# Score pairs set between the q and k products of chunks four to seven, and thirteen unused products behind each routing

## The chip, the core and the metric

The kernel runs on one core of one Trainium2 chip. The metric is the device time of one execution in microseconds (us), the median of three runs. TensorE (PE) has two clock levels, 1.2 and 2.4 GHz; the profile gives the granted clock of a stretch as a share of the upper level, 0.50 or 1.00.

## The reference, cut to what matters

The input is 4 batches of 1024 tokens with 128 features. Three blocks follow one another, each with a layer norm ahead of it and a sum with its input behind it:

```
x = x + 0.5 * ffn(layernorm(x))      # 8 experts, one per token, hidden 512
x = x + attention(layernorm(x))      # 16 heads of 8, causal, q/k/v with low-rank parts
x = x + 0.5 * ffn(layernorm(x))      # the same expert weights again

# ffn: the expert of a token is the argmax of its gate logits
logits = (x @ wg_red.T) @ wg_unit.T
e = argmax(softmax(logits)); s = max(softmax(logits))
out = s * (gelu(x @ w1[e] + b1[e]) @ w2[e] + b2[e])

# attention, per head
att = where(causal, q @ k.T / sqrt(8), -inf); y = softmax(att) @ v
```

## The kernel before

Each engine has its own program, written out in order, and waits on counters (semaphores) that other engines raise.

**A feed-forward block.** `route` on VectorE (DVE) and `gate` on PE sort the 4096 tokens by expert into 32 tiles of 128. `gate` ends with 32 small products (L1356) that turn 0/1 matrices into the list of tokens; DVE sums them to `token` (L1198) and goes on to the table `etab` of which expert each of the 39 visits uses (L1214). GpSimd (POOL) then fetches the tiles by indirect DMA (L1042) and PE starts `experts`: for each visit a transposition of the tile (L1374, `xt`), four "up" products (L1382), a gelu on ScalarE (ACT, L1289), and four "down" products (L1394) with a bias product (L1396). Between its last L1356 and its first L1374 PE's program has only waits: for `etab_done` and for the first tile, `slot_in`.

**The attention's start.** 4096 tokens go through in 8 chunks of 512, n = 0 to 7. For each, PE makes the values (`value(n)`, L743) and the q and k products (`project(n)`, L750, banks 2 and 3, one each, w = 0 and 1). DVE adds the bias to the values (`take_value`, L615). For each w ACT writes the bf16 high part (L558), DVE subtracts it (`qk_rest`, L624, the "rest"), ACT casts the rest (L561), POOL makes the third part (L492), and SyncE (SP) stores the parts to DRAM (L437, L440). A bank is free for the next chunk when its rest is taken. After chunks 0 and 1 SP reads the first quad of heads back as stacked operands `q_stk` and `k_stk` (L448, L450, semaphore `stack_in`), 16 transfers.

**The maxima.** A softmax needs its row maxima first. For each of the 8 quads of a batch and pairs of heads there are 18 "pairs" k of score products: `pair_scores` on PE (`max_scores`, L784, and for a pair on the diagonal four mask products of 64 rows and 64 columns ahead of it, L778) writes two banks of a ring of three, and `pair_maxima` on DVE (L657) reduces one bank after the other. The second bank of a pair and the first of the next can't be had before the first reduce of the pair is done, so PE waits for DVE and DVE for PE. The 18 pairs of the first quad run within chunks 4 to 7, dealt out as 4, 5, 4 and 5; nine of the second quad follow (`EARLY`). DVE joins the quad's maxima (L629), PE turns them (L761), DVE negates them (L637), POOL splits them, and SP passes them through DRAM into the stacks (`pass_maxima`, L458 and L462) before the first scores for the exponentials (L808) can start. From there on scores, exponentials (ACT, L577), masks (POOL, L537), weighted sums (L827) and maxima run in a fixed plan until the last quad.

Of the kernel before, what the change touches and what calls it, by code (L numbers as in the profile page):

```python
# [17 lines left out]
P = 128  # L18
ALU = mybir.AluOpType
# [8 lines left out]
NORM_EPS = 1e-4  # L28
LORA_SCALE = 0.5
BRANCH = 0.5  # L30
LOWEST = -3.0e38
HEADS = 16
G4 = 4
# [7 lines left out]
PARTS_RING = 3  # L41
# [6 lines left out]
def macaron_kernel(nc, x, w_attn, b_attn, la_attn, lb_attn, w_proj, b_proj, la_proj, lb_proj,  # L48
                   wg_red, wg, w1, b1, w2, b2, out):
    B, T, C = x.shape  # L50
# [3 lines left out]
    E, _, F = w1.shape  # L54
# [11 lines left out]
    CW = 512  # L66
# [16 lines left out]
    PAIRS = 2 * len(MAX_BANKS)  # L83
# [82 lines left out]
    with ExitStack() as ctx:  # L166
# [252 lines left out]

        PV_BANK = 4  # L420

        def stored(eng, n):

            for b in range(min(n, PARTS_RING)):
                for w in range(2):
                    eng.wait_ge(qk_out[b][w], (n - b + PARTS_RING - 1) // PARTS_RING * OUT_RUN[w])
# [189 lines left out]
                            bv_all[:].unsqueeze(1).broadcast_to([P, G4, C]), ALU.add).then_inc(v_got, 1)  # L616

        def attention_dve(v, moments, normalise):
            def qk_rest(n):
                for w in range(2):  # L620
                    v.wait_ge(hi_got, n * 2 + (w + 1))
                    if n > 0:
                        v.wait_ge(parts_done, n * 2 + (w - 1))
                    v.scalar_tensor_tensor(out=rf[:, w, :], in0=ps[:, 2 + w, :], scalar=b_qkv[:, w:w + 1], in1=parts[:, n % PARTS_RING, w, 0, :],  # L624
                                           op0=ALU.add, op1=ALU.subtract).then_inc(rest_got, 1)

            def join_maxima(b, q):
                v.wait_ge(ring_free, item("pair", b, q, 2 * PAIRS - 1) + 1)
# [30 lines left out]
            def maxima(b, q, k):  # L659

                if k == TURN_AT and real(b * QUADS + q - 1):
                    negate_maxima(b, q - 1)
                if real(b * QUADS + q):
                    pair_maxima(b, q, k)
                    if k == PAIRS - 1:
                        join_maxima(b, q)
# [16 lines left out]
                    normalise(1, g - 1)  # L683
            v.memset(mxb[:], LOWEST).then_inc(mx_clear, 1)
            v.wait_ge(mx_clear, 1)
            share = [k * PAIRS // (NQK // 2) for k in range(NQK // 2 + 1)]
            for n in range(NQK):
                if n in (NCH, 2 * NCH):
                    normalise(1, n // NCH + 1)
                take_value(v, n)  # L690
                qk_rest(n)
                if n >= NQK // 2:
                    for k in range(share[n - NQK // 2], share[n - NQK // 2 + 1]):
                        maxima(0, 0, k)
            for k in range(EARLY):
                maxima(0, 1, k)

# [35 lines left out]
        def attention_pe(pe):  # L733
# [9 lines left out]
                    mm = pe.matmul(ps[:, PV_BANK, a * C:(a + 1) * C], zT[:, t * P:(t + 1) * P], w_all[:, 2 * C:3 * C], start=True, stop=True)  # L743
                mm.then_inc(v_mul, 1)

            def project(n):
                for w in range(2):
                    if n > 0:
                        pe.wait_ge(rest_got, n * 2 + (w - 1))
                    pe.matmul(ps[:, 2 + w, :], w_all[:, w * C:(w + 1) * C], zT[:, n * CW:(n + 1) * CW], start=True, stop=True).then_inc(qk_put, 1)  # L750

            def ring_wait(kind, b, q, n):

# [86 lines left out]
                mm.then_inc(ring_put, 1)  # L840


            share = [k * PAIRS // (NQK // 2) for k in range(NQK // 2 + 1)]
            tr = transposes(pe, 1)
            for n in range(NQK):
                if n % NCH == 0:
                    for _ in range(NCH):
                        next(tr)
                pe.wait_ge(zt_got, NG + n + 1)
                value(n)  # L850
                project(n)
                if n >= NQK // 2:
                    for k in range(share[n - NQK // 2], share[n - NQK // 2 + 1]):
                        max_scores(0, 0, k)
            pe.wait_ge(rest_got, 2 * NQK)
            for k in range(EARLY):
                max_scores(0, 1, k)
# [457 lines left out]
        @block.tensor  # L1315
        def _(pe):
            def prepare():
                pe.wait_ge(consts, CONSTS)
                pe.wait_ge(gate_sub, 1)
                pe.transpose(ps[0:GD, 2, 0:E], wg_unit[:], ident[0:E, 0:E]).then_inc(wprep_pe, 1)  # L1320
                pe.wait_ge(wprep_got, 1)
                pe.matmul(ps[:, 2, 0:E], wgred_in[:], wgT[:], start=True, stop=True).then_inc(wprep_pe, 1)
                pe.wait_ge(wprep_got, 2)
                pe.wait_ge(bias_i, 2 * DMA)
                pe.transpose(ps[:, 2, 0:E * FK], b1_in[:], ident[0:E * FK, 0:E * FK]).then_inc(wprep_pe, 1)
                pe.wait_ge(wprep_got, 3)

            def gate(f, n):
                def quarters(g):
                    pe.wait_ge(zt_got, NG * n + g + 1)  # L1330
                    for q in range(G4):
                        t = G4 * g + q
                        mm = pe.matmul(ps[GQ * q:GQ * (q + 1), 4 + g % 2, 0:P], wgate[:], zT[:, t * P:(t + 1) * P], start=True, stop=True)
                    mm.then_inc(logit_mul, 1)

                def by_token(g):
                    pe.wait_ge(logit_got, NG * f + g + 1)
                    at = g % (NG // 2) * P
                    return pe.transpose(ps[:, 6 + g // (NG // 2), at:at + P], lgT[:, g % 2, :], ident[:])

                for g in transposes(pe, n):
                    if g >= 1:
                        quarters(g - 1)
                    if g >= 2:
                        by_token(g - 2)
                quarters(NG - 1)
                by_token(NG - 2)
                by_token(NG - 1).then_inc(logits_done, 1)
                pe.wait_ge(onehot_done, f + 1)
                oh = onehot[:].rearrange("p a e -> p e a")  # L1350
                pe.matmul(ps[:, 6, 0:NT * E], before[:], oh, start=True, stop=True)
                pe.matmul(ps[:, 6, NT * E:2 * NT * E], ones_bf[:], oh, start=True, stop=True).then_inc(counted, 1)
                pe.wait_ge(tiles_hot, f + 1)
                for a in range(NT):
                    pe.wait_ge(slots_hot, f * NT + a + 1)
                    mm = pe.matmul(ps[:, 4, 0:2 * NT], slot_hot[:, a, :], tile_val[:, a, :, :].rearrange("p v c -> p (v c)"),  # L1356
                                   start=(a == 0), stop=(a == NT - 1))
                mm.then_inc(tokens_put, 1)

            def experts(f):  # L1360
                base = f * NV
                pe.wait_ge(etab_done, f + 1)
                if f == 0:
                    pe.wait_ge(w2_in, DMA)
                    pe.wait_ge(bias_back, DMA)

                expert = {}

                def step(s):
                    if s < NT:  # L1370
                        pe.wait_ge(slot_in[s % RING], landed(f, s))
                        if s >= 2:
                            pe.wait_ge(xt_got, f * NT + s - 1)
                        pe.transpose(ps[:, s % 2, 0:P], xin[:, s, 0:C], ident[:]).then_inc(xt_put, 1)  # L1374
                    n = s - 1
                    if 0 <= n < NV:
                        pe.wait_ge(w1_got, base + n + 1)
                        pe.wait_ge(xt_got, f * NT + min(n, NT - 1) + 1)
                        if n >= 2:
                            pe.wait_ge(gelu_done, base + n - 1)  # L1380
                        for k in range(FK):
                            mm = pe.matmul(ps[:, 2 + n % 2, k * P:(k + 1) * P], w1_now[:, n % 2, k * P:(k + 1) * P],  # L1382
                                           zT[:, bass.ds((n - expert[n]) * P, P)], start=True, stop=True)
                        mm.then_inc(up_done, 1)
                    if s < NV:
                        expert[s] = expert_of(pe, s)
                    u = s - 2
                    if u >= 0:
                        e = expert.pop(u)
                        pe.wait_ge(gelu_done, base + u + 1)  # L1390
                        if u >= 2:
                            pe.wait_ge(y_got, base + u - 1)
                        for k in range(FK):
                            pe.matmul(ps[:, 6 + u % 2, 0:C], hT[:, u % 2, k, :], w2_sb[:, bass.ds(e, 1), k, :].rearrange("p e c -> p (e c)"),  # L1394
                                      start=(k == 0), stop=False)
                        pe.matmul(ps[:, 6 + u % 2, 0:C], ones_bf[:], b2_rows[:, bass.ds(e * C, C)], start=False, stop=True).then_inc(down_done, 1)  # L1396

                visits(step)

            prepare()  # L1400
            gate(0, 0)
            experts(0)
            attention_pe_weights(pe)
            attention_pe(pe)
            gate(1, 2)
            experts(1)

# [24 lines left out]
```

## Time and profile before

| | |
|---|---|
| median of 3 runs | 768.69 us (768.25 to 768.77) |
| the profiled execution, its own time | 767.49 us |
| its span, first to last instruction | 765.8 us |
| TensorE busy | 643.8 us, 84% |
| VectorE busy | 555.0 us, 72% |
| ScalarE busy | 464.2 us, 61% |
| GpSimd busy | 311.9 us, 41% |
| mean granted TensorE clock | 0.925 |

The span is the time between the first and the last instruction of the profiled execution; 1.7 us of its own time lie around it. Busy shares are averages over stages with different limits, so the parts below read single stages.

### The profile page before, as it was taken

How to read it: one execution, taken by the hardware profiler on the slowest of the kernel's cores; microseconds unless marked ns; L12 is line 12 of the kernel's file. 1: busy time of each engine (PE TensorE's matmuls, PEld its weight loads, DVE VectorE, ACT ScalarE, POOL GpSimd, SP SyncE). 2: the span in 40 equal slices, each digit the busy share in tenths (PEclk: the TensorE clock that was granted, in tenths of full speed). 3: DMA queues.
4: the chain of work that ended last, by engine and by line, in shares of the span. 5: the costliest groups of instructions: out<-in, count | busy, mean ns of one | idle time of the engine just before them, and what ended most of it. 6: DMA issues, size and time to landing. Idle time of an engine off the chain costs nothing.

```text
span 765.8 us, 21075 instructions
## 1 busy us (share of the span) xinstructions
PE 643.8 (84%) x7426; PEld 372.5 (49%) x7426; DVE 555.0 (72%) x1306; ACT 464.2 (61%) x862; POOL 311.9 (41%) x525
## 2 busy tenths in 40 slices
PE   2569998376649999999999999999999887479996
PEld 1259998242313443344334433343334336269996
DVE  6654443777778999999999999999999109554442
ACT  3415554372317778777877787777787774415553
POOL 5047775342212342234222432244223313057775
PEclk9859999686858999999999999999999999769999
DMA  9853311968320111012101110111010003233311
GB/s 290 217 132 104 90 54 39 227 197 289 126 87 1 52 54 39 17 51 53 44 13 51 53 52 4 51 54 51 13 43 5 5 2 111 79 98 105 86 52 40
DMA packets 61618, 59.94 MB, mean 78 GB/s; under 512 B 9242, under 2 KB 49034, under 8 KB 61517
## 3 DMA queue, kind: packets, MB, share of 16 engines
q1 hardware_dynamic: 56396, 45.74, 20.9%
q0 software_dynamic: 5120, 12.85, 5.8%
q8 instruction: 64, 1.05, 0.6%
q14 instruction: 38, 0.30, 0.1%
HBM read 34.74 MB, written 23.73 MB: 76 GB/s over the span
## 4 chain that ended last, share of the span: by engine, by line
PE 60%; DVE 24%; ACT 4%; issue 4%; DMA 3%; POOL 3%; POOLq 0%; SPq 0%; DVEq 0%; ACTq 0%
DVE mxb L657 15%; PE ps L827 13%; PE ps L1382 10%; PE ps L1394 9%; PE ps L784 9%; PE ps L808 6%; PE ps L778 2%; PE ps L837 2%; DVE stats L1113 2%; PE ps L750 2%; ACT arena L577 2%; POOL arena L537 1%; PE ps L1356 1%; PE ps L743 1%; PE ps L1374 1%
## 5 line engine op out<-in xcount | busy, mean ns | idle before, releaser
L657 DVE TENSOR_REDUCE mxb<-ps 128x4 f32<-128x512 f32 x576 | 357.6, 683 | 24.9 <-PE ps L784 20.4
L577 ACT ACTIVATE arena<-ps 128x1024 f32<-128x1024 f32 (+3 forms) x384 | 297.3, 815 | 89.8 <-PE ps L808 84.8
L827 PE MATMUL ps<-arena 128*32 128x256 f32 (+3 forms) x3072 | 183.5, 336 | 5.0 <-POOL arena L537 3.9
L1289 ACT ACTIVATE arena<-ps,arena 128x128 f32<-128x128 f32 x312 | 89.2, 369 | 104.5 <-PE ps L1382 104.5
L537 POOL TENSOR_SCALAR_AFFINE_SELECT arena<-arena 128x256 f32<-128x256 f32 x256 | 101.7, 407 | 119.6 <-ACT arena L577 117.0
L784 PE MATMUL ps<-arena 56*128 56x128 bf16 (+2 forms) x1280 | 116.8, 270 | 22.4 <-DVE mxb L657 18.6
L808 PE MATMUL ps<-arena 59*128 59x512 bf16 (+3 forms) x768 | 121.3, 330 | 5.9 <-ACT arena L577 3.7
L827 PEld LDWEIGHTS ps<-arena 128*32 128x32 f32 x3072 | 67.3, 108 | 83.1 <-issue 69.1
L784 PEld LDWEIGHTS ps<-arena 56*128 56x128 bf16 x1280 | 43.7, 95 | 100.6 <-DVE mxb L657 78.7
L1042 POOL DMA_INDIRECT arena<-rows_d,token x64 | 65.2, 1019 | 66.4 <-DVE token L1198 47.5
L1244 DVE SCALAR_TENSOR_TENSOR arena<-ps,arena 128x128 f32 (+1 forms) x78 | 27.4, 351 | 87.8 <-PE ps L1396 87.8
L1382 PE MATMUL ps<-zT,arena 128*128 (+1 forms) x624 | 87.1, 285 | 0.1
L1394 PE MATMUL ps<-w_sb,arena 128*128 (+1 forms) x624 | 83.8, 278 | 0.6 <-ACT arena L1289 0.6
L1382 PEld LDWEIGHTS ps<-zT,arena 128*128 128x128 f32 x624 | 79.5, 199 | 0.6 <-issue 0.4
L1394 PEld LDWEIGHTS ps<-w_sb,arena 128*128 128x128 f32 x624 | 76.9, 194 | 1.1 <-ACT arena L1289 1.0
L511 POOL CAST nm_parts<-nm 32x128 bf16<-32x128 f32 x16 | 4.5, 282 | 154.5 <-DVE nm L637 154.5
L808 PEld LDWEIGHTS ps<-arena 59*128 59x128 bf16 x768 | 36.6, 94 | 51.8 <-issue 24.9
L1230 DVE COPY arena<-w_sb 128x516 f32 (+1 forms) x78 | 33.4, 428 | 7.8 <-ACT arena L1289 5.2
L922 ACT ACTIVATE z_sb<-x_sb,shift,rstd 128x128 f32<-128x128 f32 x48 | 19.8, 484 | 31.0 <-DVE shift L1133 31.0
L1048 POOL DMA_INDIRECT x_d<-arena,token x32 | 31.8, 993 | 13.9 <-DVE arena L1244 7.8
L778 PE MATMUL ps<-mask_row,mask_one 64*64 64x512 bf16 x256 | 27.2, 413 | 11.7 <-DVE mxb L657 10.2
L1032 POOL TENSOR_TENSOR rstd<-lnw,minus_half 128x8 f32<-128x8 f32 x12 | 20.7, 1722 | 39.8 <-DVE lnw L1126 39.8
(153 smaller groups left out, 578.2 us busy)
## 6 DMA issues: line engine op xcount, KB each, us to landing
arena<-k_d SPq DMA_DIRECT2D x32, 224.0 KB
arena<-q_d SPq DMA_DIRECT2D x224, 32.0 KB
k_d<-arena SPq DMA_DIRECT2D x16, 384.0 KB, 3.8
rows_d<-z_sb SPq DMA_DIRECT2D x8, 544.0 KB, 5.6
q_d<-arena SPq DMA_DIRECT2D x8, 384.0 KB, 3.7
x_sb<-in_L_attn_x_dram SPq DMA_DIRECT2D x4, 512.0 KB, 5.9
w_sb<-in_L_ffn_w_dram SPq DMA_DIRECT2D x1, 2048.0 KB, 8.9
rows_d<-in_L_attn_x_dram SPq DMA_DIRECT2D x1, 2048.0 KB, 21.1
```

What stands on the lines that cost most here:

```text
L537: pool.affine_select(out=tri, in_=tri, compare_op=ALU.is_ge, fill=0.0, base=0, pattern=[[0, 2], [1, P]], channel_multiplier=-1).then_inc(c ...
L577: act.activation(prob[:, t % PRING, g, :, 0:n], ps[:, 2 * g:2 * g + 2, 0:n], ACT.Exp, scale=SCALE).then_inc(exp_done[g], 1)
L657: v.tensor_reduce(outs, ins, AX_X, ALU.max).then_inc(ring_free, 1)
L778: pe.matmul(ps[queries, banks[hh], :].rearrange("p (a k) -> p a k", k=P), mask_one[rows, part, queries], mask_row[rows, part:part + 1, :]. ...
L784: mm = pe.matmul(ps[:, banks[hh], at:at + n * P], q_stk[rows, q % QUADS, pr, i * P:(i + 1) * P], k_stk[rows, q % QUADS, pr, j * P:(j + n) ...
L808: mm = pe.matmul(ps[:, 2 * g + hh, 0:n], k_stk[rows, r, g, j * P:(j + 1) * P], q_stk[rows, r, g, (c + 1) * CW - n:(c + 1) * CW], start=Tru ...
L827: mm = pe.matmul(ps[32 * h:32 * h + 32, PV_BANK, CW - n + lo:CW - n + hi], v_aug[:, r, j, h, :], prob[:, t % PRING, h // 2, h % 2, lo:hi], ...
L1042: pool.indirect_dma_start(out=xin[:, s, :], out_offset=None, in_=rows_d, in_offset=bass.IndirectOffsetOnAxis(ap=token[:, s:s + 1].bitcast( ...
L1230: v.tensor_copy(w1_now[:, s % 2, :], w1_sb[:, bass.ds(expert[s], 1), :].rearrange("p e f -> p (e f)")).then_inc(w1_got, 1)
L1289: gelu = act.activation(hT[:, n % 2, k, :], ps[:, 2 + n % 2, k * P:(k + 1) * P], ACT.Gelu, bias=w1_now[:, n % 2, F + k:F + k + 1])
L1382: mm = pe.matmul(ps[:, 2 + n % 2, k * P:(k + 1) * P], w1_now[:, n % 2, k * P:(k + 1) * P], zT[:, bass.ds((n - expert[n]) * P, P)], start=T ...
L1394: pe.matmul(ps[:, 6 + u % 2, 0:C], hT[:, u % 2, k, :], w2_sb[:, bass.ds(e, 1), k, :].rearrange("p e c -> p (e c)"), start=(k == 0), stop=F ...
```

## The change

Two edits. In chunks 4 to 7 the pairs no longer stand behind both q and k products: the first pair stands between the values and the q product, the second between the q and the k product, the rest behind. On DVE two pairs are reduced before the q rest, one between the q and the k rest, and what is left after it. The function `leading(n)` deals out the same 4, 5, 4 and 5 pairs as before. Behind the last L1356 of each routing PE makes 13 products of a 128x128 matrix of ones with 512 columns of ones into bank 5, which nobody reads; they wait for nothing and nothing waits for them.

```diff
+STAY_BUSY = 13
...
+        def leading(n):
+            m = n - NQK // 2
+            return range(m * PAIRS // (NQK // 2), (m + 1) * PAIRS // (NQK // 2)) if m >= 0 else ()
...
-            def qk_rest(n):
-                for w in range(2):
-                    v.wait_ge(hi_got, n * 2 + (w + 1))
+            def qk_rest(n, w):
+                v.wait_ge(hi_got, n * 2 + (w + 1))
...
                 take_value(v, n)
-                qk_rest(n)
-                if n >= NQK // 2:
-                    for k in range(share[n - NQK // 2], share[n - NQK // 2 + 1]):
-                        maxima(0, 0, k)
+                lead = leading(n)
+                for k in lead[0:2]:
+                    maxima(0, 0, k)
+                qk_rest(n, 0)
+                for k in lead[2:3]:
+                    maxima(0, 0, k)
+                qk_rest(n, 1)
+                for k in lead[3:]:
+                    maxima(0, 0, k)
...
                 value(n)
-                project(n)
-                if n >= NQK // 2:
-                    for k in range(share[n - NQK // 2], share[n - NQK // 2 + 1]):
+                lead = leading(n)
+                for w in range(2):
+                    for k in lead[w:w + 1]:
                         max_scores(0, 0, k)
+                    project(n, w)
+                for k in lead[2:]:
+                    max_scores(0, 0, k)
...
                 mm.then_inc(tokens_put, 1)
+                for _ in range(STAY_BUSY):
+                    pe.matmul(ps[:, 5, :].rearrange("p (a k) -> p a k", k=P), ones_bf[:], ones_bf[:].unsqueeze(1).broadcast_to([P, G4, P]),
+                              start=True, stop=True)
```

Line numbers move by 5 to 13 with the change. On PE the place in chunks 4 and 5 reads as follows before (w_all 128x128 and 128x512 are the values and the q and k products, mask_row the masks, arena the pairs' score products):

```order
L743 MATMUL ps<-w_all,zT 128x128 x4
L750 MATMUL ps<-zT,w_all 128x512 x2
L778 MATMUL ps<-mask_row,mask_one 64x512 x4
L784 MATMUL ps<-arena 128x128 x8
L784 MATMUL ps<-arena 128x256 x4
L784 MATMUL ps<-arena 128x512 x4
L743 MATMUL ps<-w_all,zT 128x128 x4
L750 MATMUL ps<-zT,w_all 128x512 x2
L784 MATMUL ps<-arena 128x256 x4
```

and with the change:

```order
L752 MATMUL ps<-w_all,zT 128x128 x4
L786 MATMUL ps<-mask_row,mask_one 64x512 x4
L792 MATMUL ps<-arena 128x128 x8
L758 MATMUL ps<-zT,w_all 128x512
L792 MATMUL ps<-arena 128x256 x4
L758 MATMUL ps<-zT,w_all 128x512
L792 MATMUL ps<-arena 128x512 x4
L752 MATMUL ps<-w_all,zT 128x128 x4
L792 MATMUL ps<-arena 128x256 x4
L758 MATMUL ps<-zT,w_all 128x512
```

The first pair of chunk 4, and with it PE's wait for the first quad's stacks, now stands ahead of both products of that chunk. On DVE chunk 4 reads before (v_all is `take_value`, b_qkv the rests, mxb the reduces):

```order
L615 TENSOR_TENSOR v_all<-ps,bv_all 128x512
L624 SCALAR_TENSOR_TENSOR arena<-ps,b_qkv,arena 128x512 x2
L657 TENSOR_REDUCE mxb<-ps 128x4 x2
L657 TENSOR_REDUCE mxb<-ps 128x2x2 x2
L657 TENSOR_REDUCE mxb<-ps 128x4 x4
```

and with the change:

```order
L621 TENSOR_TENSOR v_all<-ps,bv_all 128x512
L662 TENSOR_REDUCE mxb<-ps 128x4 x2
L662 TENSOR_REDUCE mxb<-ps 128x2x2 x2
L629 SCALAR_TENSOR_TENSOR arena<-ps,b_qkv,arena 128x512
L662 TENSOR_REDUCE mxb<-ps 128x4 x2
L629 SCALAR_TENSOR_TENSOR arena<-ps,b_qkv,arena 128x512
L662 TENSOR_REDUCE mxb<-ps 128x4 x2
```

Four reduces moved ahead of the first rest and six ahead of the second; the number of instructions is the same. Behind a routing PE's program with the change reads (before, the row with x13 is missing):

```order
L1366 MATMUL ps<-arena 128x64 x32
L1370 MATMUL ps<-ones_bf 128x512 x13
L1387 MATMUL ps<-ident,arena 128x128
L325 TENSOR_LOAD etab
L325 ISA x2
```

The 13 unused products stand between the last product of the routing and the first transposition of a gathered tile, ahead of PE's waits for the table and the tile.

## Rows read from the trace of the kernel before

**Rows 1.** The page: busy time by engine, and the granted clock in 40 slices.

```profile
PE 643.8 (84%) x7426; PEld 372.5 (49%) x7426; DVE 555.0 (72%) x1306; ACT 464.2 (61%) x862; POOL 311.9 (41%) x525
...
PEclk9859999686858999999999999999999999769999
```

**Rows 2.** Windows behind both routings: us, busy PE, PEld, DVE, ACT, POOL, PEclk, DMA.

```profile
44.50:50.30 5.80, 0.01 (x1) 0.00 (x0) 2.38 (x10) 0.00 (x0) 3.70 (x4) 0.50 0.28 70
50.30:56.70 6.40, 5.89 (x27) 5.63 (x28) 1.59 (x5) 2.29 (x8) 4.88 (x6) 0.50 0.40 107
56.70:60.70 4.00, 4.00 (x38) 3.97 (x38) 1.91 (x6) 1.83 (x7) 3.09 (x4) 1.00 0.36 101
675.40:679.60 4.20, 0.01 (x1) 0.00 (x0) 2.38 (x10) 0.00 (x0) 2.48 (x3) 0.50 0.12 32
679.60:684.70 5.10, 4.33 (x19) 4.07 (x20) 1.38 (x5) 1.14 (x4) 3.88 (x5) 0.50 0.41 109
```

**Rows 3.** In order of time behind both routings: start, us, [idle before <-releaser].

```profile
50.38 0.45 PE L1374 MATMUL ps<-ident,arena 128*128 128x128 f32 x1 [5.87 <-DMA arena<-rows_d,token]
51.26 0.47 PE L1374 MATMUL ps<-ident,arena 128*128 128x128 f32 x1 [0.43 <-issue]
...
53.48 1.14 ACT L1289 ACTIVATE arena<-ps,arena 128x128 f32<-128x128 f32 x4 [21.49 <-PE ps L1382]
...
56.78 0.22 PE L1396 MATMUL ps<-b_rows,ones_bf 128*128 128x128 bf16 x1
56.84 0.29 PE L1374 MATMUL ps<-ident,arena 128*128 128x128 f32 x1
56.96 1.06 PE L1382 MATMUL ps<-zT,arena 128*128 x8
...
679.67 0.45 PE L1374 MATMUL ps<-ident,arena 128*128 128x128 f32 x1 [4.26 <-DMA arena<-rows_d,token]
680.81 0.47 PE L1374 MATMUL ps<-ident,arena 128*128 128x128 f32 x1 [0.69 <-DMA arena<-rows_d,token]
681.08 1.91 PE L1382 MATMUL ps<-zT,arena 128*128 128x128 f32 x8
...
685.67 0.28 PE L1374 MATMUL ps<-ident,arena 128*128 128x128 f32 x1
```

**Rows 4.** Windows of chunks 4 to 7 and of the nine early pairs.

```profile
169.98:213.38 43.40, 27.95 (x156) 13.35 (x154) 31.43 (x50) 11.62 (x19) 9.41 (x9) 0.74 0.63 208
213.38:227.30 13.92, 6.94 (x47) 1.79 (x43) 11.78 (x20) 0.74 (x1) 2.96 (x6) 0.50 0.23 58
```

**Rows 5.** DVE in order of time, chunks 4 to 7.

```profile
171.96 0.75 DVE L624 SCALAR_TENSOR_TENSOR arena<-ps,b_qkv,arena 128x512 f32<-128x512 f32 x1 [1.30 <-ACT arena L558]
...
174.31 5.25 DVE L657 TENSOR_REDUCE mxb<-ps 128x4 f32<-128x512 f32 x8
180.28 0.69 DVE L615 TENSOR_TENSOR v_all<-ps,bv_all 128x512 f32<-128x512 f32 x1 [0.72 <-PE ps L743]
...
209.06 3.87 DVE L657 TENSOR_REDUCE mxb<-ps 128x4 f32<-128x512 f32 x6 [0.23 <-PE ps L784]
```

**Rows 6.** PE's weight loads and products where chunk 4 meets the stacks.

```profile
172.85 0.11 PEld L778 LDWEIGHTS ps<-mask_row,mask_one 64*64 64x64 bf16 x4 [1.52 <-DMA arena<-q_d]
...
169.31 3.58 PE L750 MATMUL ps<-zT,w_all 128*128 128x512 f32 x4
```

**Rows 7.** PE at 0.50: a pair on the diagonal, and scores of 512 columns.

```profile
186.74 0.64 PE L778 MATMUL ps<-mask_row,mask_one 64*64 64x512 bf16 x4 [0.80 <-DVE mxb L657]
187.31 0.61 PE L784 MATMUL ps<-arena 56*128 56x128 bf16 x8
...
225.75 1.06 PE L808 MATMUL ps<-arena 59*128 59x512 bf16 x4
```

**Rows 8.** SP's queue: the last stores of parts and the passing of maxima.

```profile
208.60 1.91 SPq L440 DMA_DIRECT2D k_d<-arena  x3
220.32 1.58 SPq L462 DMA_DIRECT2D arena<-nm_d  x2
```

More of the change, by code:

```diff
@@ L618, in attention_dve @@
         def attention_dve(v, moments, normalise):
-            def qk_rest(n):
-                for w in range(2):
-                    v.wait_ge(hi_got, n * 2 + (w + 1))
[L622 to L625, printed above, removed]
+            def qk_rest(n, w):
+                v.wait_ge(hi_got, n * 2 + (w + 1))
+                if n > 0:
+                    v.wait_ge(parts_done, n * 2 + (w - 1))
+                v.scalar_tensor_tensor(out=rf[:, w, :], in0=ps[:, 2 + w, :], scalar=b_qkv[:, w:w + 1], in1=parts[:, n % PARTS_RING, w, 0, :],
+                                       op0=ALU.add, op1=ALU.subtract).then_inc(rest_got, 1)
             def join_maxima(b, q):
@@ L685, in attention_dve @@
             v.wait_ge(mx_clear, 1)
-            share = [k * PAIRS // (NQK // 2) for k in range(NQK // 2 + 1)]
             for n in range(NQK):
@@ L744, in value, with project @@
                 mm.then_inc(v_mul, 1)
[L746 to L750, printed above, removed]
+            def project(n, w):
+                if n > 0:
+                    pe.wait_ge(rest_got, n * 2 + (w - 1))
+                pe.matmul(ps[:, 2 + w, :], w_all[:, w * C:(w + 1) * C], zT[:, n * CW:(n + 1) * CW], start=True, stop=True).then_inc(qk_put, 1)
             def ring_wait(kind, b, q, n):
@@ L840, in turn_out @@
                 mm.then_inc(ring_put, 1)
-            share = [k * PAIRS // (NQK // 2) for k in range(NQK // 2 + 1)]
             tr = transposes(pe, 1)
```

## The prediction

> **What bounds the kernel now.** I read the page first. PE is the busiest engine, and its granted clock is at the upper level in most slices, but four places dip: behind the first routing (slices 2 and 3), in the attention's start (slices 8 to 13), and around the second routing [rows 1]. The change touches exactly such places, so I read windows and rows there. Behind both routings PE does nothing for 5.8 and 4.2 us at a clock of 0.50, and then makes the first visits at 0.50 too: 5.89 us of work in the stretch 50.3 to 56.7, and 4.33 in 679.6 to 684.7. Only then is 1.00 granted [rows 2]. The first transposition waits for the gathered tile (DMA), not for PE [rows 3].
>
> In chunks 4 to 7 no engine is full. DVE works 31.43 of the 43.40 us between its values of chunk 4 (169.98) and the joined maxima (213.38), so it stands 11.97 [rows 4]. Its waits are of two kinds. It waits for ACT's high part ahead of the rests, 1.30 the first time, and for PE at the handover to the next chunk and inside pairs, 0.72 and 0.23 [rows 5]. Eleven such waits, the first and the last of them shown, make 11.1; 0.85 are small gaps between instructions. There is work for DVE in that time, but its reduces stand behind the rests, and PE's pairs behind its two products.
>
> **The unused products.** They add 26 products, 13 at each routing. The rows have no bf16 product of 128 rows with 512 columns, so I bound one at clock 0.50. Below: four score products of 512 columns, two side by side, took 1.06, or 0.27 each [rows 7]. Above: four fp32 passes of 512 columns took 3.58, or 0.90 each [rows 6]. I take 0.48, from the nearest row in kind: a bf16 product of 128 columns began 0.06 ahead of its successor at 1.00 [rows 3], so 0.24 for 512 columns at 1.00 and twice that at 0.50. Thirteen would be 6.2 us at 0.50. They do the work that raises the clock: in the second block 1.00 came 3.6 us after dense work began (681.08 to 684.70), in the first 5.4 us after the second transposition (51.26 to 56.70) [rows 2, 3]. In 3.6 us 7.5 products are done and 5.5 are left at 0.24; in 5.4 us 11.2 and 1.8. So the products take 3.6 + 1.3 = 4.9 us or 5.4 + 0.4 = 5.8 us. From 44.5 they end at 49.4 to 50.3, and the first tile comes at 50.38, so they are hidden. From 675.4 they end at 680.3 to 681.2; the first transposition could start at 679.67, but the second waits for its own tile to 680.81 [rows 3], so the path moves by 0 to 0.5 us.
>
> The Trainium skill, "TensorE: Matmul & The Clock Gate", section "Back-to-back issue gap", gives 512 columns divided by 1.2 GHz, 0.43 us; by that estimate 13 take 5.5 us at the lower level and the sum would be the same within 0.3 us. No row here shows it.
>
> What they give is the first visits at 1.00. First block: second transposition at 51.26, up products 0.12 behind it and 1.06 long (56.84, 56.96), to 52.4; gelu 1.14 and 0.05 to be noticed, to 53.6; down products, as long as the up ones, to 54.7, where the fourth transposition starts. It started at 56.84, so 2.1 us. Second block: the same from 680.81 gives 684.3 for 685.67, so 1.4, less the 0 to 0.5 above: 1.1 [rows 3]. From there a visit takes what it took before. Sum **3.2 us**; bounds 0 (the clock does not hold) and 3.5.
>
> **The joined pairs.** No instruction is added. PE's first pair of chunk 4 now stands ahead of both products of the chunk, and with it the wait for the first quad's stacks. Before, that wait ended at 172.85, just as the k product ended (169.31 + 3.58), so it cost nothing [rows 6]. The transfers were issued behind chunk 1 and come no earlier with the change. Now both products and all later PE work queue behind that wait, and PE stands for some 3.3 us; who waits behind it is ACT, then DVE's rests. This is the price of the edit.
>
> What DVE does instead: the first pair (diagonal, clock 0.50) needs 0.57 for the masks and 0.61 for its scores [rows 7], so the first reduce starts at 172.85 + 1.22 = 174.07, about where it did (174.31). What is left for DVE is 31.43 less its values of 0.69, 30.7 us; with the 0.85 of gaps and no wait it would end at 205.7 instead of 213.38: 7.7 us at most [rows 4, 5]. Now the waits that stay. In chunk 4 the second pair comes behind the q product (half of 3.58): 174.0 + 1.8 + 0.6 = 176.4, and a pair's two reduces take 1.31 (5.25 for eight), to 175.4: wait 1.0. At a handover DVE waited 0.72 at clock 0.50; at 1.00 the four value products are half as long and end before the reduces do. I take half of it three times, 1.1. The waits ahead of a rest are gone, since ACT's 0.7 us runs under 2.6 us of reduces. So the end is at 205.7 + 2.1 = 207.8, a gain of **5.6 us**. Bounds: 1.0 in every chunk and 0.72 three times, 6.2 of waits, leaves 1.5; only the 1.0 of chunk 4 leaves 6.7.
>
> What is late next: the rests of chunk 7 now follow three pairs (3.9 us), so the last stores (issued to 210.5) move forward by some 1.7 us only while the maxima move by 5.6. SP must have stored all before it passes the maxima, which it read back from 220.32 [rows 8]; of the 9.8 us between them 5.9 stay. The nine early pairs go on as before, 13.9 us in which PE and DVE alternate [rows 4], and the first scores at 225.75 [rows 7] follow PE's own order. Behind that the plan is unchanged, so I expect the shift to travel to the end.
>
> **Sum.** 3.2 + 5.6 = 8.8 us. The profiled execution took 767.49, so its like would take 758.7; it lies 1.2 below the median of the runs, so I forecast 768.69 - 8.8 = **759.9 us**.
>
> **Rivals.**
> 1. *The clock falls again, or rises too late.* Between the end of the products and the visits PE still waits for tiles and has gaps of 0.4 to 0.7 us [rows 3]. If 1.00 is lost there, the 3.2 us are gone and the second block may pay 0.5 to 1: 763.1 to 764. For it: PE granted 0.50 after each idle stretch [rows 2]. Against it: the idle stretch left is about 1 us, not 5. The Trainium skill, "TensorE: Matmul & The Clock Gate", section "HAM oscillation — how this bites in real kernels", tells of bursts shorter than the waits between them that start throttled each time; by that rule this rival would hold, and the trace agrees so far as that it shows both late rises.
> 2. *The stack wait eats the join.* PE's lost 3.3 us is not made up, DVE waits behind every product, and only 1.5 us is left: 768.69 - 1.5 - 3.2 = 764.0. For it: PE was working, 27.95 us of 43.40, at a clock of 0.74 on average. Against it: that leaves PE 15 us of room [rows 4].
> 3. *Better than forecast.* DVE waits only in chunk 4 and the clock holds: 6.7 + 3.5 gives 758.5. If the early pairs also ran at DVE's own 11.78 us instead of 13.92 [rows 4], 2.1 more, 756.4.
> 4. *Nothing to be measured.* Rivals 1 and 2 together: 768.69 - 1.5, and up to 1 back for the second block, 767.2 to 768.2.
> 5. *Slower.* The unused products, by themselves, are too long. At 0.90 each (the fp32 row) thirteen take 11.7 us at 0.50 if the clock doesn't rise for them: they end 5.8 us behind the first tile of block one and 7.4 behind that of block two. Less the 3.5 of the clock and the 5.6 of the join that is 4.1 slower, 772.8. It decides from 26 d = 5.9 + 4.2 + 9.1, d = 0.74 us for a product. Against it: they are bf16 and the nearest row says 0.48.
>
> **How the numbers follow.** The forecast has 0.55, with a range of its own of 757.5 to 762.5 (the join between 2 and 6.7, the clock between 2 and 3.5). Rival 1 has 0.18, rival 2 0.11, rival 3 0.06, rival 4 0.05, rival 5 0.05. Range for 8 in 10: 756.8 to 764.6, which holds the forecast, rival 3 and most of rivals 1 and 2. This kernel's measurement can tell about 0.2%, 1.5 us, from no change: faster by more than that 0.90, within it 0.05, slower 0.05.
>
> **What would show it.** Right: 13 products on PE behind each L1356 row, the first visits' up products at 1.06 instead of 1.9 for eight, PEclk 1.00 in the stretch behind 50.4 and soon behind 679.7; the masks of chunk 4 still starting at about 172.8 (less the first block's shift) with PE idle ahead of them; no more waits for ACT ahead of DVE's rests; L629 some 7.7 us earlier in the span (2.1 from the first block, 5.6 from the join), with the early pairs still 13.9. Wrong: a wait for the stacks much longer than 3.3, waits for PE in the middle of each chunk, a wait of the first scores for nm_d, or the products running past 50.4. What would upset all of it is a steady part of the attention that gives the shift back.

## The result, and the profile after

The changed kernel took 761.47 us (median of four runs, 759.67 to 764.02), the kernel before 768.73 on the same chip: a ratio of 0.991 [0.988, 0.994]. I had forecast 759.9, with a range of 756.8 to 764.6. The profiled execution of after is the longest of its four (764.02), so where single stretches are read below, other executions stand beside it.

The page of after, against [rows 1]: the dip in slice 3 is a little less deep, the one in slices 8 to 13 is not gone, and slice 35, ahead of the second routing, has 5 where it had 7.

```profile
span 762.3 us, 21127 instructions
...
PE 652.3 (86%) x7452; PEld 372.5 (49%) x7452; DVE 554.2 (73%) x1306; ACT 463.9 (61%) x862; POOL 311.1 (41%) x525
...
PEclk9869999587659999999999999999999999579998
```

Windows of after behind both routings, in the chunks with pairs, and of the early pairs (us, then busy PE, PEld, DVE, ACT, POOL, then PEclk, DMA share and GB/s), against [rows 2, 4]:

```profile
44.50:50.50 6.00, 4.81 (x15) 1.69 (x15) 2.38 (x10) 0.00 (x0) 3.64 (x4) 0.69 0.30 67
50.50:55.00 4.50, 3.90 (x18) 3.73 (x19) 1.12 (x4) 1.14 (x4) 3.58 (x4) 0.62 0.40 109
55.00:60.00 5.00, 5.00 (x49) 4.96 (x47) 2.55 (x8) 3.03 (x11) 3.78 (x5) 1.00 0.38 102
673.10:677.60 4.50, 4.50 (x15) 1.61 (x15) 2.38 (x10) 0.00 (x0) 2.55 (x3) 0.65 0.11 31
677.60:682.30 4.70, 3.80 (x29) 3.24 (x29) 1.60 (x5) 1.89 (x7) 3.60 (x4) 1.00 0.40 117
...
209.66:223.56 13.90, 6.95 (x47) 1.78 (x43) 11.79 (x20) 0.71 (x1) 2.95 (x6) 0.50 0.38 117
172.60:209.66 37.06, 28.64 (x156) 12.38 (x156) 29.80 (x48) 11.38 (x18) 9.59 (x9) 0.73 0.60 201
```

Behind the second routing the clock is 1.00 from the first tile on, as forecast. Behind the first it rose within the products (mean 0.69) and fell again among the first visits (0.62). PE of after in order of time shows it, against [rows 3]: start, us, and in brackets the idle time before it.

```profile
44.57 4.74 PE L1370 MATMUL ps<-ones_bf 128*128 128x512 bf16 x13
50.52 0.30 PE L1387 MATMUL ps<-ident,arena 128*128 128x128 f32 x1 [1.21 <-DMA arena<-rows_d,token]
51.40 0.34 PE L1387 MATMUL ps<-ident,arena 128*128 128x128 f32 x1 [0.58 <-DMA arena<-rows_d,token]
51.57 1.97 PE L1395 MATMUL ps<-zT,arena 128*128 128x128 f32 x8
...
673.16 4.48 PE L1370 MATMUL ps<-ones_bf 128*128 128x512 bf16 x13
677.62 0.30 PE L1387 MATMUL ps<-ident,arena 128*128 128x128 f32 x1
678.72 0.33 PE L1387 MATMUL ps<-ident,arena 128*128 128x128 f32 x1 [0.81 <-DMA arena<-rows_d,token]
678.89 1.07 PE L1395 MATMUL ps<-zT,arena 128*128 128x128 f32 x8
```

The products end at 49.31 and 677.64, ahead of the first tile in the first block and with it in the second. The first up products take 1.97 in the first block (half clock) and 1.07 in the second (full).

Where chunk 4 meets the stacks, PE of after reads, against [rows 6]:

```profile
166.11 1.16 PE L752 MATMUL ps<-w_all,zT 128*128 128x128 f32 x8 [2.13 <-ACT zT L939]
172.60 0.64 PE L786 MATMUL ps<-mask_row,mask_one 64*64 64x512 bf16 x4 [5.33 <-DMA arena<-q_d]
173.18 0.61 PE L792 MATMUL ps<-arena 56*128 56x128 bf16 x8
173.71 2.07 PE L758 MATMUL ps<-zT,w_all 128*128 128x512 f32 x2
...
188.14 1.97 PE L924 MATMUL ps<-ident,z_sb 128*128 128x128 f32 x8
189.94 1.90 PE L752 MATMUL ps<-w_all,zT 128*128 128x128 f32 x8
```

And DVE, against [rows 5]:

```profile
173.82 1.29 DVE L662 TENSOR_REDUCE mxb<-ps 128x4 f32<-128x512 f32 x2 [5.42 <-PE ps L792]
176.36 1.29 DVE L662 TENSOR_REDUCE mxb<-ps 128x4 f32<-128x512 f32 x2 [1.25 <-PE ps L792]
177.57 0.74 DVE L629 SCALAR_TENSOR_TENSOR arena<-ps,b_qkv,arena 128x512 f32<-128x512 f32 x1
178.53 1.29 DVE L662 TENSOR_REDUCE mxb<-ps 128x4 f32<-128x512 f32 x2 [0.22 <-PE ps L792]
...
191.88 0.69 DVE L621 TENSOR_TENSOR v_all<-ps,bv_all 128x512 f32<-128x512 f32 x1 [2.32 <-PE ps L752]
...
201.56 1.29 DVE L662 TENSOR_REDUCE mxb<-ps 128x4 f32<-128x512 f32 x2 [0.85 <-PE ps L792]
...
204.68 1.29 DVE L662 TENSOR_REDUCE mxb<-ps 128x4 f32<-128x512 f32 x2 [1.17 <-PE ps L792]
...
209.24 0.42 DVE L634 TENSOR_REDUCE mx<-mxb 128x32 f32<-128x256 f32 x1
```

No rest waits for ACT any more. The waits named behind the first pair make 1.25 + 0.22 + 2.32 + 0.85 + 1.17 = 5.8 us, all for PE. The stretch from the stacks to the joined maxima is 37.06 us (172.60 to 209.66); before, it was 40.53 (172.85 to 213.38), at a mean clock of 0.75, against 0.73 now.

### The profile page after: what moved, and what is told of

Same layout as the page of the kernel before. It is cut to its first block, busy times and chain, and to the rows that moved or that the text cites. A ratio compares the mean times of both kernels' runs of the same rounds, so it can differ in the third digit from the quotient of the medians.

```text
span 762.3 us, 21127 instructions
## 1 busy us (share of the span) xinstructions
PE 652.3 (86%) x7452; PEld 372.5 (49%) x7452; DVE 554.2 (73%) x1306; ACT 463.9 (61%) x862; POOL 311.1 (41%) x525
## 4 chain that ended last, share of the span: by engine, by line
PE 58%; DVE 24%; DMA 5%; issue 5%; POOL 3%; ACT 3%; SPq 1%; POOLq 0%; DVEq 0%; ACTq 0%
DVE mxb L662 15%; PE ps L835 13%; PE ps L1395 9%; PE ps L1407 9%; PE ps L792 9%; PE ps L816 6%; PE ps L786 3%; PE ps L845 2%; DVE stats L1123 2%; ACT arena L583 2%; PE ps L758 1%; POOL arena L543 1%; PE ps L1366 1%; DMA arena<-nm_d 1%; PE ps L924 1%
## 5 line engine op out<-in xcount | busy, mean ns | idle before, releaser
L1395 PE MATMUL ps<-zT,arena 128*128 (+1 forms) x624 | 85.2, 280 | 0.0
L1395 PEld LDWEIGHTS ps<-zT,arena 128*128 128x128 f32 x624 | 77.7, 196 | 0.7 <-issue 0.5
```

## The experiments

The first theory is the prediction's: two gains that add, the clock behind the routings and DVE's order in the chunks. Its rivals: one of the two does it all; or the order's gain is cut short by the stall that it makes, through the late products or through the clock.

Single executions of one kernel differ, among other things in where the clock falls, so I read each from its ratio to the kernel before on the same chip (given with its 95% interval; it is not the quotient of the two medians), and, since a difference of 3 us between two variants is hardly more than these intervals, from three stretches of its trace. The table is worked out from the traces: **r1** and **r2** from the last product of a routing (the end of the 32 small ones) to the start of the fourth transposition of a tile, **join** from the first masks of chunk 4 to the end of the joined maxima, **clock** the mean granted clock in the latter. e0 to e3 ran on one chip, e4, e5, e6 and e8 on a second, e9, e7 and e10 on a third, e12 on a fourth.

```
kernel                              r1    join  clock    r2   ratio to before [95%]
before                            12.33  40.53  0.75  10.26
e2 products only                  10.35  41.58  0.68   9.98  0.9961 [0.9939, 0.9984]
e1 join only                      10.93  36.00  0.78   9.91  0.9914 [0.9890, 0.9937]
after                             11.32  37.06  0.73   8.96  0.9908 [0.9879, 0.9937]
e0 after again                    10.17  36.24  0.78   9.14  0.9878 [0.9849, 0.9908]
e9 after, third time              10.31  37.02  0.73   8.99  0.9920 [0.9890, 0.9951]
e4 18 products, first routing     10.36  34.63  0.84   8.91  0.9879 [0.9858, 0.9900]
e5 26 products each               11.36  36.78  0.73  12.28  0.9929 [0.9905, 0.9952]
e3 chunk 4 in the old order       11.39  33.78  0.84   9.03  0.9850 [0.9826, 0.9873]
e6 transpositions early            9.86  32.76  0.92   9.48  0.9873 [0.9853, 0.9894]
e7 e3 and e6                      10.31  34.09  0.84   9.30  0.9863 [0.9838, 0.9888]
e8 products in the stall           9.96  32.80  0.93   9.44  0.9875 [0.9852, 0.9898]
e10 e6 and e8                     11.28  31.16  0.98   9.10  0.9846 [0.9821, 0.9871]
e12 before, products in chunks    10.89  36.99  0.86  10.90  0.9911 [0.9882, 0.9940]
```

**e0 and e9: the changed kernel again.**

> The changed kernel once more, for its median over more runs. My theory: the gain is 3.5 to 4 us from the joined pairs and about 3 us from the unused products, and the times spread because the granted clock falls at other places in each execution; so 761.5, spread over 759.5 to 764. The rival, that the first profiled execution (764.02) is the rule and the faster ones are luck: 763 or more.

> The changed kernel a third time, beside the two below on one chip. 761, from the stacks to the joined maxima 36 to 37.

Measured: 762.09 (before 769.70) and 761.74 (before 768.48). With the first comparison that is 7.3, 7.6 and 6.7 us faster. In both the clock held behind the first routing, where it had fallen in the first profile.

**e1: the join alone.**

```diff
-STAY_BUSY = 13
+STAY_BUSY = 0
```

> The joined pairs without the unused products. By the prediction's term the join is worth 5.6: 763.1. By the profile of the changed kernel, where chunks 4 to 7 took 3.5 less from the landing of the stacks to the joined maxima: 765.0. If the clock in the chunks and not the order gave the gain: 768.

Measured: 761.73, or 0.9914 of 769.70, 6.6 us (4.8 to 8.5). The join is the larger part; it gives more than the 3.5 of the first profile, and the 5.6 of the prediction's term is inside its interval.

**e2: the products alone,** in the kernel before.

```diff
+                for _ in range(13):
+                    pe.matmul(ps[:, 5, :].rearrange("p (a k) -> p a k", k=P), ones_bf[:], ones_bf[:].unsqueeze(1).broadcast_to([P, G4, P]),
+                              start=True, stop=True)
```

> The unused products without the joined pairs. By the prediction's term: 3.2 less than before, 765.5. If the clock falls again ahead of the first visits in most executions, as in the profile of the changed kernel (first block 0.8, second 1.3): 766.6. If the products only delay the first tile: 768.7 or more.

Measured: 767.19, 0.9961 of 769.70, 3.0 us (1.2 to 4.7). 6.6 + 3.0 is 9.6; both together gave 9.4 on that chip (0.9878), and 7.5 by the mean of the changed kernel's three ratios (0.9902). The parts add within their intervals. The products alone don't do it all. That the join does isn't excluded by the whole times: its 0.9914 lies among the changed kernel's 0.9878, 0.9908 and 0.9920, and its median beside e0's 762.09. What the products give is shown by e2, whose interval ends below 1, and by the shorter stretches behind the routings.

**e3: chunk 4 in the old order,** both products ahead of all four pairs, chunks 5 to 7 as changed.

```diff
-                    for k in lead[w:w + 1]:
+                    for k in () if behind else lead[w:w + 1]:
...
-                for k in lead[2:]:
+                for k in lead if behind else lead[2:]:
```

Here `behind` is true for chunk 4; DVE's order is undone the same way.

> The changed kernel, but chunk 4 keeps its old order: both products and both rests, then its four pairs. Its products then run while the stacks are still on their way. If the stall of 5.3 us at the stacks costs time: 1.5 to 2 less than the changed kernel, near 759.7, the four pairs of chunk 4 reduced without a wait from 174. If the stall is made up by the chunk's later work: the same, 761.5.

Measured: 758.75, 0.9850. The median is 3.3 us below e0's on the same chip, the intervals overlap; in its own stretch the join is 33.78 against 36.24. PE of e3 in order of time, where chunk 4 meets the stacks:

```profile
166.99 3.19 PE L759 MATMUL ps<-zT,w_all 128*128 128x512 f32 x4
172.04 0.41 PE L787 MATMUL ps<-mask_row,mask_one 64*64 64x512 bf16 x4 [1.87 <-DMA arena<-q_d]
172.39 0.40 PE L793 MATMUL ps<-arena 56*128 56x128 bf16 x8
173.57 0.39 PE L793 MATMUL ps<-arena 56*128 56x256 bf16 x4 [0.78 <-DVE mxb L662]
```

PE works through 3.19 us of the stall and stands for 1.87 in place of 5.33; the masks take 0.41, where after's took 0.64 at half clock. That the stall which the new order makes in chunk 4 costs something is likely by these rows, but not shown by one execution: e4, with the new order in chunk 4, has a join of 34.63 at the same clock. I had looked for the price in the products that come late; this run can't say whether it lies there or in the clock.

**e8: unused products in the stall,** the order as changed.

```diff
+                for _ in range(12 if n == NQK // 2 else 0):
+                    pe.matmul(ps[:, 5, :].rearrange("p (a k) -> p a k", k=P), ones_bf[:], ones_bf[:].unsqueeze(1).broadcast_to([P, G4, P]),
+                              start=True, stop=True)
                 for w in range(2):
                     for k in lead[w:w + 1]:
```

> The changed kernel with 12 unused products ahead of the first pair of chunk 4, while PE waits for the stacks. They raise the clock for chunk 4's products but do none of its work. If the stall costs through the clock that falls in it: 1 to 1.5 less than the changed kernel, chunk 4's products at 1.1 instead of 2.1 us. If it costs because the products come late: the same, though the clock is 1.00, and only the old order in chunk 4 gives the 2 us.

Measured: 758.05, 0.9875. PE of e8 at the same place:

```profile
166.61 3.58 PE L860 MATMUL ps<-ones_bf 128*128 128x512 bf16 x12
170.93 0.41 PE L786 MATMUL ps<-mask_row,mask_one 64*64 64x512 bf16 x4 [0.74 <-DMA arena<-q_d]
171.27 0.40 PE L792 MATMUL ps<-arena 56*128 56x128 bf16 x8
171.60 1.12 PE L758 MATMUL ps<-zT,w_all 128*128 128x512 f32 x2
```

The q product still comes behind the masks and the first pair, but it takes 1.12 in place of 2.07, and DVE reduces two pairs in a row where after had waits of 1.25 and 0.22:

```profile
171.70 2.67 DVE L662 TENSOR_REDUCE mxb<-ps 128x4 f32<-128x512 f32 x4 [4.15 <-PE ps L792]
```

The join falls to 32.80. So in this execution it is the clock: with the products left behind the first pair, work that nobody reads takes 1.8 to 4.3 us off the stretch. The six profiled executions with this order in the chunks and nothing in the stall (after, e0, e9, e1, e4, e5) have 34.6 to 37.1, and the shorter, the higher their clock (37.1 to 36.8 at 0.73, 36.2 and 36.0 at 0.78, 34.6 at 0.84). The whole time doesn't show the gain: 0.9875 is not to be told from the changed kernel, nor from e4 (0.9879) on the same chip.

**e6: the transpositions for chunks 6 and 7 ahead of chunk 5's last three pairs,** so that the values of chunk 6 don't wait behind them.

```diff
-                if n % NCH == 0:
+                if n % NCH == 0 and n < 6:
...
+                if n == 5:
+                    for _ in range(NCH):
+                        next(tr)
                 for k in lead[2:]:
```

> The changed kernel with the transpositions for chunks 6 and 7 ahead of chunk 5's last three pairs instead of behind them. DVE waited 2.3 us at the handover to chunk 6 in the changed kernel. If such waits are what is left of the join's 7.7: 1.5 to 2 less. If DVE has that time elsewhere again: the same.

Measured: 758.51, 0.9873. DVE of e6 at the handover to chunk 6:

```profile
184.83 2.47 DVE L662 TENSOR_REDUCE mxb<-ps 128x4 f32<-128x512 f32 x4
187.30 0.69 DVE L621 TENSOR_TENSOR v_all<-ps,bv_all 128x512 f32<-128x512 f32 x1
```

The wait of 2.32 in after is gone, and the join is 32.76 at a clock of 0.92. How much of that is the wait and how much the clock, this one execution can't say, and the whole time is not to be told from the changed kernel, nor from e4 on the same chip.

**e7: e3 and e6 together.**

> The changed kernel with chunk 4 in its old order and the transpositions for chunks 6 and 7 ahead of chunk 5's last three pairs. If the two waits add: from the stacks to the joined maxima 31 to 32, near the 31.5 that DVE's own work needs, and 4 to 5 less than the changed kernel. If they are one and the same wait: 32.8 and 2 to 3 less.

Measured: 759.05, 0.9863; join 34.09. Neither 31 to 32 nor 32.8 came, and it is not better than either: the clock was 0.84, and chunk 4 in the old order has the waits for ACT again.

**e10: e6 and e8 together.**

> The changed kernel with the same early transpositions and 12 unused products in the stall, chunk 4 in its new order. If what the stall cost was the clock alone: the same stretch as with chunk 4 in its old order, 31 to 32. If chunk 4's late products cost too: 1 more than that.

Measured: 756.26, 0.9846 [0.9821, 0.9871], the lowest median of all; its interval is clear of that of e9, the changed kernel on the same chip (0.9890 to 0.9951), and of the first comparison's; e0's reaches into it. Its page, its windows and its DVE:

```profile
PEclk9869999599869999999999999999999999779999
```

```profile
171.78:202.94 31.16, 21.52 (x156) 9.74 (x156) 29.54 (x48) 11.43 (x18) 9.60 (x9) 0.98 0.72 242
```

```profile
172.56 2.67 DVE L662 TENSOR_REDUCE mxb<-ps 128x4 f32<-128x512 f32 x4 [4.42 <-PE ps L792]
...
183.21 1.29 DVE L662 TENSOR_REDUCE mxb<-ps 128x4 f32<-128x512 f32 x2 [0.63 <-PE ps L792]
...
202.52 0.42 DVE L634 TENSOR_REDUCE mx<-mxb 128x32 f32<-128x256 f32 x1
```

DVE works 29.54 of 31.16 us, and one wait of 0.63 is left. This is close to DVE's own time: with this work for DVE, an order can take at most some 1.6 us more from the stretch.

**e12: the old order with the clock held,** two unused products behind each pair of chunks 4 to 7.

```diff
                         max_scores(0, 0, k)
+                        for _ in range(2):
+                            pe.matmul(ps[:, 0, :].rearrange("p (a k) -> p a k", k=P), ones_bf[:], ones_bf[:].unsqueeze(1).broadcast_to([P, G4, P]),
+                                      start=True, stop=True)
```

> The kernel before, with two unused products behind each pair of chunks 4 to 7, so that the clock stays up there with the old order. From the stacks to the joined maxima the old order took 40.5 and 41.6. If the joined pairs gain through the clock alone: 36 to 37, as they do. If they gain through the order, by taking away DVE's waits ahead of the rests: only the slow products' share goes, 38 to 39, and the waits for ACT stay, about 1 us ahead of a chunk's first rest.

Measured: 761.04, 0.9911; join 36.99. Windows and DVE of e12:

```profile
171.91:208.90 36.99, 31.53 (x188) 11.57 (x188) 29.45 (x47) 9.05 (x15) 8.82 (x9) 0.86 0.67 226
```

```profile
179.98 1.61 DVE L624 SCALAR_TENSOR_TENSOR arena<-ps,b_qkv,arena 128x512 f32<-128x512 f32 x2 [0.89 <-ACT arena L558]
```

Without the join, but with a better clock (0.86 for 0.75 before), the stretch is as short as that of the join at 0.73. The 0.89 for ACT ahead of the rests stays in every chunk from 5 on. By the expectation 36 to 37 would speak for a gain through the clock alone. It doesn't, since the changed kernel reaches that length at a clock no better than before's (0.73 for 0.75), and at a like clock, 0.84, the new order in e4 takes 34.63. Order and clock are two gains: either alone gives 36 to 37, both 32.8 (e8), and with e6's transpositions as well 31.2 (e10).

**e4 and e5: how many products.** Eighteen behind the first routing (`range((18, 13)[f])`), and 26 behind each (`STAY_BUSY = 26`).

> The changed kernel with 18 unused products in the first routing instead of 13; they then end near 50.4, where the first tile comes, instead of 49.3. If the clock falls again ahead of the first visits because PE stands there for 1.2 us: the fourth transposition near 54.8 instead of 56.1 and 0.5 to 1.3 less than the changed kernel. If that fall is a matter of the execution alone: no difference. If the longer row of products delays the first tile: up to 0.5 more.

> The changed kernel with 26 unused products at each routing. By the changed kernel's rows 13 more cost 2.8 us at the upper clock: they end near 52.1 and 680.4 on its time axis, 1.6 behind the first tile of the first block and 2.8 behind that of the second, of which 1.7 are behind the second tile's arrival. So 2.5 to 3.5 more than the changed kernel. If what lies behind a routing isn't on the path: no difference.

Measured: 758.31, 0.9879, not to be told from the changed kernel (0.988 to 0.992); and 762.80, 0.9929, clear of e4 on the same chip, while its interval reaches into those of the first comparison and of e9. PE of e5 behind both routings, and the products alone in windows of e5 (us, busy PE with the count of products touched, PEclk, DMA share, GB/s):

```profile
44.52 7.55 PE L1370 MATMUL ps<-ones_bf 128*128 128x512 bf16 x26
...
670.72 8.47 PE L1370 MATMUL ps<-ones_bf 128*128 128x512 bf16 x26
679.03 0.38 PE L1387 MATMUL ps<-ident,arena 128*128 128x128 f32 x2
```

```profile
44.52:47.52 3.00, 3.00 (x8) 0.50 0.07 1
49.50:52.00 2.50, 2.50 (x12) 1.00 0.40 130
```

The products at the ends of a window are cut, so 3.00 / 8 and 2.50 / 12 are a little low; from start to start the trace has 0.43 us at 0.50 and 0.22 at 1.00. With 26 the first transposition waits for PE instead of for its tile, and r2 is 12.28, some 3 us over that of 13. Rival 5's mechanism is real, but 13 products are on the near side of it.

## Why the prediction was right, and where its terms were off

The sign and the sum held: 8.8 us forecast, 7.3, 7.6 and 6.7 measured. Both terms were a little too large, and for reasons that the runs name.

- **The price of a product** was taken as 0.48 us at 0.50 and 0.24 at 1.00; it is 0.43 and 0.22 (e5), and 13 took 4.74 and 4.48 where I had 4.9 to 5.8. The end, at 49.31, is 0.1 before the forecast range. The Trainium skill, "TensorE: Matmul & The Clock Gate", section "Back-to-back issue gap", gives 0.43 us by 512 columns and 1.2 GHz; the trace agrees, with starts 0.43 us apart at 0.50.
- **The unused products: 3.2 us forecast, some 1.9 measured.** The term that was mis-sized is the first block's 2.1. Over nine executions with 13 products r1 is 10.6 in the mean, against 11.4 in the three without (12.33, 10.93, 10.89): 0.8 us. r2 is 9.2 over ten against 10.4 over three (10.26, 9.91, 10.90): 1.1, as forecast. Two things took the rest in the first block. The profiled execution of before, from which I worked, was the worst of the three. And in three of the nine (after, e3, e10) the clock fell again among the first visits, r1 11.3 to 11.4, where the other six have 10.2 (against 12.3 in the before that I worked from, the 2.1 of the forecast). That is **rival 1** in part: its mechanism came in a third of the executions, in the first block alone, and cost some 1.2 us each time. The rule named with it (section "HAM oscillation — how this bites in real kernels" of the same page of the Trainium skill: short bursts between longer waits start throttled) agrees with these three executions, whose transpositions of 0.3 us stand between waits of 1.21 and 0.58 us in after, but not with the other six: e0's first wait is longer, 1.72, its second is 0.58 as well, and its clock held. In the second block the clock fell in no run with 13 products; after's wait there is 0.81 us. Why it falls in some executions and not in others is open. e0's first tile:

```profile
50.25 0.30 PE L1387 MATMUL ps<-ident,arena 128*128 128x128 f32 x1 [1.72 <-DMA arena<-rows_d,token]
```

- **The joined pairs: 5.6 us forecast, 4.8 measured** in the stretch itself (40.53 and 41.58 in the old order, 41.05 in the mean; 34.63 to 37.06 in the six executions of the new one, 36.3), inside the bounds of 1.5 to 6.7. The first reduce came at 173.82, 1.22 behind the stacks at 172.60, to the hundredth what was worked out. The waits for ACT are gone, as forecast. What was off is the list of waits that stay: 2.1 in the forecast, 5.8 in the profile. The 1.0 of chunk 4 is 1.25. The handovers, which I took as half of 0.72 three times, are 0, 2.32 and 0: ahead of chunk 6 PE makes eight transpositions and waits for nothing else, 1.97 us at half clock, and only then the values; I had read the old trace's 0.72 at a handover without transpositions (chunk 5) and carried it to the other two, though the old trace had 1.96 ahead of chunk 6:

```profile
193.99 0.69 DVE L615 TENSOR_TENSOR v_all<-ps,bv_all 128x512 f32<-128x512 f32 x1 [1.96 <-PE ps L743]
```

  And in chunk 7 the half clock leaves 0.85 and 1.17 inside the pairs. The unforeseen 3.7 of waits would leave 1.9 of the 5.6; that the joined maxima of this execution still stand 3.7 ahead is luck, since three other terms were off the other way: DVE's busy time came out at 29.80 where I had 30.7, its small gaps at 0.2 where I had 0.85, and the first reduce at 173.82 where I had 174.07.
- **The stall at the stacks, rival 2.** PE stood 5.33 us in place of 3.3: its values came some 2 us earlier in this execution, and the stacks, which hang on the stores of chunk 1, only 0.25. The rival had the place right and missed the clock. I had taken the price as products that come late; in e8 they still come behind the first pair, at full clock, and DVE waits for none of them in chunk 4: the q product takes 2.07 us in after and 1.12 in e8. The join is 36.3 in the mean of six executions with the stall open and 32.8 in the one with the stall filled, 3.5 us of a gain that could have been 8.3 (41.05 less 32.8); the rival had taken 4.1 out of 5.6. That the stall alone brings the half clock is not shown: before had 0.75 without it, e5 0.73 with a stall of 2.42 us, and e6 0.92 with one of 3.35 left open.
- **Behind the chunks** most went as said. The early pairs took 13.90, [rows 4] had 13.92. The last stores were issued by 210.1, 0.4 earlier than before where I had 1.7, and the maxima read back from 216.61, so 6.5 us lie between them, where I had 5.9:

```profile
208.53 1.59 SPq L446 DMA_DIRECT2D k_d<-arena  x3
...
216.61 1.58 SPq L468 DMA_DIRECT2D arena<-nm_d  x2
```

- **What the pair of profiles can't show.** The joined maxima of after stand 3.7 us ahead of before's, not 7.7, and the spans differ by 3.5. In e0 they stand 6.8 ahead (206.62), in e9 5.7 (207.73). Of after's missing time 1.2 us is the fall behind the first routing; and from the joined maxima to the end of the second routing it took 463.7, before 462.0; its clock was lower where the second routing starts (slice 35 of the page). That stretch lies between 458.8 and 465.4 over all runs, with no side taken by kernels with the change.

## What to carry to other kernels

A wait of TensorE can have two prices: the time itself, which may be hidden, and the clock of the work behind it (here a q product of 2.07 us that takes 1.12 at full clock). When an edit moves a wait ahead of work, look at what stands behind it at which clock, and see whether unused products that end before the wait does can fill it; what they may take is bounded by the event that is waited for. And a new order of work on two engines is only as good as the handovers that it keeps: list for each of them what the producer does first, since the one with extra work in front (here the transpositions) will be the new wait.

## What the runs showed of the hardware

Products of ones by ones into a bank that nobody reads raise the granted clock: behind the second routing it was 1.00 at the first tile in after, 0.50 before. With 3.58 us of them in the stall at the stacks the next 33 us ran at a mean clock of 0.93 (e8), where the six executions with the same order and no products there had 0.73 to 0.84. And executions of one kernel differ by nearly 1%, 756.7 to 763.5 us in the six runs of e0; of three profiles of the same changed kernel one has the clock falling behind the first routing (r1 11.32) and two have not (10.17, 10.31). That this fall makes the whole spread is not shown.
